# A transformer kernel on one core: shifted attention scores on four row groups, expert weights spread by DMA

## The diff under test

The shifted scores become eight products of 256 columns on 32 rows in place of four of 512 on 64. They are issued together, after the next tile's first half maximum; their first half uses the plain scores' banks. `QZ` halves. The turn of the next tile moves to the end of a tile's work, and two VectorE steps move. In the mixtures, the router weights stay fp32 and SyncE's DMA copies each expert's row to 64 partitions, up to four chunks ahead; the selection products and their copies go. The third chunk's gate and up products are issued before the last tile's output.

```diff
-        QZ = lay(1, [2, 4, P])
+        QN = sb("q_tok_max", [P, 2, 304])
+        QZ = lay(1, [2, 2, P])
...
+            def spread_weights(m):
+                for gq in range(2):
+                    sp.wait_ge(S["wt_evac"], C + 2 * m.m + gq + 1)
+                    for c in range(m.routed):
+                        r = m.r0 + gq * m.routed + c
+                        sp.wait_ge(S["h_ready"], C + r + 1 - WB_SLOTS)
+                        for e in range(2):
+                            sp.dma_start(WB[64 * e:64 * e + 64, r % WB_SLOTS, :],
+                                         WTs[2 * c + e:2 * c + e + 1, gq, :].unsqueeze(1).to_broadcast([1, 64, GT * P])).then_inc(
+                                wb_landed[r % WB_SLOTS], 16)
+
+            for m in moes:
+                spread_weights(m)
...
-                        pool.wait_ge(S["wb_evac"], C + r + 1)
+                        pool.wait_ge(wb_landed[r % WB_SLOTS], 32 * (r // WB_SLOTS + 1))
                         pool.wait_ge(S["down_done"], C + Q - 1)
-                        g.tensor_tensor(H[:, Q % 2, :], HU[:, r % 2, :], WB[:, r % 2, :], ALU.mult).then_inc(S["h_ready"], 1)
+                        g.tensor_tensor(H[:, Q % 2, :], HU[:, r % 2, :], WB[:, r % WB_SLOTS, :], ALU.mult).then_inc(S["h_ready"], 1)
...
-                    s.activation(flat(PTs[:, k, r]), SKQ[:, :], ACT.Exp, scale=ATT_SCALE).then_inc(S["exp_done"], 1)
+                    s.activation(flat(PTs[:, k, r]), [NAT[:, 0:1024], SKQ[:, :]][r], ACT.Exp, scale=ATT_SCALE).then_inc(S["exp_done"], 1)
...
-                def wb(q):
-                    if q % m.chunks == m.routed:
-                        return
-                    r = m.r(q)
-                    act.wait_ge(S["wb_done"], C + r + 1)
-                    act.wait_ge(S["h_ready"], C + r - 1)
-                    s.activation(WB[:, r % 2, :], MK[:, :], ACT.Copy).then_inc(S["wb_evac"], 1)
...
                     for half in range(2):
-                        top = QN[:, k, 64 * half + 32:64 * half + 224].rearrange("p (r x) -> p r x", r=2)[:, :, 0:4]
-                        sc = NAT[:, 1024 * half:1024 * half + 1024].rearrange("p (r j k) -> p r j k", r=2, j=4)
-                        last = v.tensor_reduce(top, sc, AX.X, ALU.max)
-                    last.then_inc(S["max_ready"], 1)
+                        top = QN[:, k, 64 * half + 16:64 * half + 240].rearrange("p (r y) -> p r y", r=2)[:, :, 0:64].rearrange(
+                            "p r (s x) -> p s r x", s=2)[:, :, :, 0:2]
+                        sc = NAT[:, 1024 * half:1024 * half + 1024].rearrange("p (s r j k) -> p s r j k", s=2, r=2, j=2)
+                        v.tensor_reduce(top, sc, AX.X, ALU.max).then_inc(S["max_ready"], 1)
...
-                        for r in range(2):
-                            qx = MX[:, r * P:(r + 1) * P].unsqueeze(1).to_broadcast([P, 4, P])
-                            v.tensor_tensor(QZ[:, r], qx, blk[:, r].unsqueeze(2).to_broadcast([P, 4, P]), ALU.mult).then_inc(S["qz_ready"], 1)
+                        qx = MX[:, 0:2 * P].rearrange("p (r q) -> p r q", r=2).unsqueeze(2).to_broadcast([P, 2, 2, P])
+                        v.tensor_tensor(QZ[:, :], qx, blk[:, :, :].unsqueeze(3).to_broadcast([P, 2, 2, P]), ALU.mult).then_inc(S["qz_ready"], 2)
...
                     q_blocks(T)
+                    if T.has(-2):
+                        norm_o(T, -2)
                     if T.last:
                         next_norm()
+                    if T.has(-3):
+                        new_stats(T, -3)
                     if T.has(3):
                         norm_x(T, 3)
                     if T.has(1):
...
                         stats_group(layer, 1)
                     if T.has(-2):
                         add(T, -2)
-                    if T.has(-1):
-                        norm_o(T, -1)
-                    if T.has(-2):
-                        new_stats(T, -2)
...
-                    steps.mark(v.tensor_copy(W3[:, :, 0:E], w32[:, :, 0:E]))
-                    steps.settle()
-                    steps.mark(v.tensor_tensor(wr1[:, :, 0:E], w32[:, :, 0:E], W3[:, :, 0:E], ALU.subtract))
-                    steps.settle()
-                    steps.mark(v.tensor_copy(W3[:, :, E:2 * E], wr1[:, :, 0:E]))
-                    steps.settle()
-                    steps.mark(v.tensor_tensor(wr2[:, :, 0:E], wr1[:, :, 0:E], W3[:, :, E:2 * E], ALU.subtract))
-                    steps.settle()
-                    v.tensor_copy(W3[:, :, 2 * E:3 * E], wr2[:, :, 0:E]).then_inc(S["w3_ready"], 1)
+                    dve.wait_ge(S["wt_done"], C + n)
+                    v.tensor_tensor(w32[:, :, 0:E], pp[:, :, 0:E], RR[:, :, 0:E], ALU.subtract).then_inc(S["w_ready"], 1)
 
...
-                    pe.wait_ge(S["max_ready"], C + n)
+                    pe.wait_ge(S["max_ready"], C + 2 * n)
+                    pe.wait_ge(S["exp_done"], C + 2 * n - 3)
                     for i in range(4):
                         rows = slice(32 * i, 32 * i + 32)
                         mm(B[i][:, :], QT[rows, k, :], KM[rows, k].rearrange("p j k -> p (j k)"), start=True,
                            stop=True).then_inc(S["s_done"], 1)
 
-                def turn(T):
-
-                    n, k = N0 + T.t, T.k
-                    pe.wait_ge(S["max_ready"], C + n + 1)
-                    after = 2 if T.has(1) else 1
+                def turn(T, off=0):
+
+                    n, k = N0 + T.t + off, (T.k + off) % 2
+                    pe.wait_ge(S["max_ready"], C + 2 * n + 2)
+                    after = 2 if T.has(1 + off) else 1
                     pe.wait_ge(S["q_evac"], C + n + after)
                     pe.wait_ge(S["qn_evac"], C + n + after)
-                    pe.wait_ge(S["xt_evac"], C + n + (3 if T.has(2) else after))
+                    pe.wait_ge(S["xt_evac"], C + n + (3 if T.has(2 + off) else after))
                     for r in range(2):
                         last = tr(MX[:, r * P:(r + 1) * P], QN[:, k, r * P:(r + 1) * P], ident[:, :])
                     last.then_inc(S["qx_done"], 1)
 
-                def shifted(T, r):
+                def shifted(T):
 
                     n, k = N0 + T.t, T.k
-                    pe.wait_ge(S["qz_ready"], C + 2 * n + r + 1)
-                    if r == 0:
-                        pe.wait_ge(S["kl_ready"], C + n + 1)
-                    pe.wait_ge(S["exp_done"], C + 2 * n + r)
-                    for i in range(2):
-                        rows = slice(64 * i, 64 * i + 64)
-                        mm(B[4 + i][:, :], KL[rows, k, r], QZ[rows, r].rearrange("p j q -> p (j q)"), start=True,
-                           stop=True).then_inc(S["skq_done"], 1)
+                    pe.wait_ge(S["kl_ready"], C + n + 1)
+                    pe.wait_ge(S["exp_done"], C + 2 * n)
+                    pe.wait_ge(S["ot_evac"], C + N0 + max(T.t - 1, 0))
+                    pe.wait_ge(S["max_ready"], C + 2 * n + (3 if T.has(1) else 2))
+                    for r in range(2):
+                        pe.wait_ge(S["qz_ready"], C + 2 * n + r + 1)
+                        for i in (0, 2, 1, 3):
+                            rows = slice(32 * i, 32 * i + 32)
+                            last = mm(B[4 * (i % 2) + i // 2][:, 2 * P * r:2 * P * (r + 1)], KL[rows, k, r],
+                                      QZ[rows, r].rearrange("p j q -> p (j q)"), start=True, stop=True)
+                            if r == 1:
+                                last.then_inc(S["skq_done"], 1)
...
                 def body(T):
-                    turn(T)
+                    if T.has(1):
+                        scores(T, 1)
+                    if a == 0 and T.first:
+                        setup_v(0, 0)
                     if T.has(-2):
                         ot(T, -2)
-                    if T.has(1):
-                        scores(T, 1)
-                    shifted(T, 0)
-                    if a == 0 and T.first:
-                        setup_v(0, 0)
+                    if T.has(3):
+                        xt(T, 3)
                     if T.has(-1):
                         pv(T, 0, -1)
                         pv(T, 1, -1)
-                    if T.has(3):
-                        xt(T, 3)
                     if T.has(2):
                         q(T, 2)
+                    shifted(T)
                     if T.last and beside:
                         pe.wait_ge(S["qz_ready"], C + 2 * NT * (a + 1))
                         beside.xt_group(0)
...
                     if a > 0 and T.first:
                         pe.wait_ge(x_new, NT * ATT[a])
                         keep_warm(MY, 4)
-                    shifted(T, 1)
                     if a == 0 and T.first:
                         setup_v(0, 1)
+                    if T.has(1):
+                        turn(T, 1)
...
                         beside.weights_t(0)
+                        beside.gate_up(2)
...
-                def spread(q):
-
```

(106 more changed lines are left out.)

35 lines of the change are left out of this document (7 added, 28 removed).

## The program it belongs to

```python
x = x + attention(layernorm(x), ctx)      # layers 0, 2, 6
#   scores = q k^T / sqrt(8); attn = softmax(scores); out = (attn v) @ Wo
x = x + moe(layernorm(x))                 # layers 1, 5
#   w = top_k(softmax(x @ router))
#   y = shared_mlp(x) + sum_e w[:, e] * ((silu(x @ wg[e]) * (x @ wu[e])) @ wd[e])
```

## Baseline

| | |
|---|---|
| median of 3 runs | 476.96 us (475.05 to 477.69) |
| profiled execution | 474.69 us, span 472.9 us, granted clock 0.893 |
| busy: PE, DVE, ACT, POOL | 400.0, 308.5, 219.1, 189.9 us |
| 22 to 74 us (first attention) | PE 49.03 and DVE 38.65 of 52.00 us, clock 0.99 |
| 320 to 372 us (second mixture) | PE 50.45 and DVE 22.65 of 52.00 us, clock 0.97 |
| 372 to 425 us (third attention) | PE 48.74 and DVE 44.16 of 53.00 us, clock 1.00 |

### Its profile

One profiled execution on the slowest core, in us unless ns is written; L12 is line 12 of the kernel. 1 busy time (PEld: TensorE's weight loads), 2 busy tenths in 40 slices (PEclk: granted clock), 3 DMA queues, 4 the chain that ended last, 5 costly groups with the idle time before them and its releaser, 6 DMA issues.

```text
span 472.9 us, 8751 instructions
## 1 busy us (share of the span) xinstructions
PE 400.0 (85%) x2778; PEld 236.6 (50%) x2778; DVE 308.5 (65%) x839; ACT 219.1 (46%) x464; POOL 189.9 (40%) x366
## 2 busy tenths in 40 slices
PE   6799987899899966945979886689999899978965
PEld 5355544555555445335978333435555545536343
DVE  4478865367788846489654667654254598876853
ACT  2255544444355441683304854244343345544676
POOL 3435634338256528025021255533336555624000
PEclk9599999799999999985989957578999999998965
DMA  6850000000000000000000000000000000000001
GB/s 173 210 117 2 1 1 2 0 1 2 0 1 2 1 3 1 0 0 0 1 1 1 1 2 0 1 0 2 0 1 1 2 0 1 2 1 1 1 1 46
DMA packets 16792, 6.94 MB, mean 15 GB/s; under 512 B 8025, under 2 KB 16622, under 8 KB 16750
## 3 DMA queue, kind: packets, MB, share of 16 engines
q1 hardware_dynamic: 16750, 6.41, 5.4%
HBM read 5.88 MB, written 0.52 MB: 14 GB/s over the span
## 4 chain that ended last, share of the span: by engine, by line
PE 51%; DVE 13%; issue 8%; ACT 6%; POOL 3%; POOLq 0%; DVEq 0%; ACTq 0%
PE bank_skq L1860 7%; PE bank_nat L2015 5%; PE bank_nat L2016 5%; PE bank_nat L1836 4%; PE bank L1877 3%; PE bank L2089 3%; PE bank_skq L2039 3%; PE bank L2039 3%; PE bank_skq L2028 1%; POOL h_rstd L620 1%; PE bank L1900 1%; PE bank L1848 1%; DVE arena L1255 1%; PE bank_nat L2130 1%; DVE chunk_max L1219 1%
## 5 line engine op out<-in xcount | busy, mean ns | idle before, releaser
L741 ACT ACTIVATE arena<-bank_skq 128x1024 f32<-128x1024 f32 x48 | 49.2, 1025 | 64.6 <-PE bank_skq L1860 64.6
L1521 DVE TENSOR_REDUCE q_tok_max<-bank_nat 128x8 f32<-128x1024 f32 x48 | 56.4, 1215 | 8.5 <-PE bank_nat L1836 8.5
L1860 PE MATMUL bank_skq<-arena 64*128 64x512 f32 x192 | 54.2, 641 | 2.3 <-DVE arena L1537 1.5
L579 POOL TENSOR_TENSOR arena<-arena 128x512 f32<-128x512 f32 x24 | 32.2, 1345 | 48.8 <-DVE arena L1664 27.7
L1664 DVE TENSOR_TENSOR arena<-arena,bank_nat 128x512 f32<-128x512 f32 x24 | 16.5, 688 | 44.8 <-ACT arena L829 41.6
L829 ACT ACTIVATE arena<-bank_nat 128x512 f32<-128x512 f32 x28 | 16.7, 596 | 45.2 <-PE bank_nat L2016 45.2
L457 POOL TENSOR_TENSOR var_eps<-mean_var,eps_col 128x1 f32<-128x1 f32 x32 | 6.2, 192 | 73.7 <-DVE mean_var L1064 54.9
L2015 PE MATMUL bank_nat<-xn_group_feat,w_gate 128*128 128x512 f32 x56 | 33.6, 685 | 0.0
L2016 PE MATMUL bank_nat<-xn_group_feat,w_up 128*128 128x512 f32 x56 | 31.1, 638 | 0.0
L1836 PE MATMUL bank_nat<-arena,q_feat 32*128 32x512 f32 x192 | 28.3, 660 | 2.2 <-issue 1.5
L511 POOL TENSOR_TENSOR arena<-k_feat,headmask 128x512 f32<-128x512 f32 x24 | 25.1, 1044 | 11.1 <-PE bank_nat L1836 9.1
(11 more groups left out here) (347 smaller groups left out, 940.6 us busy)
## 6 DMA issues: line engine op xcount, KB each, us to landing
x_res<-in_x_dram SPq DMA_DIRECT2D x2, 256.0 KB, 3.1
ctx_tok<-in_ctx_dram SPq DMA_DIRECT2D x2, 256.0 KB, 3.4
t_nat<-in_L_ffn_w_dram SPq DMA_DIRECT2D x2, 256.0 KB
w_gate<-in_L_ffn_Wg_dram SPq DMA_DIRECT2D x1, 512.0 KB, 4.3
w_up<-in_L_ffn_Wu_dram SPq DMA_DIRECT2D x1, 512.0 KB, 5.1
w_down<-in_L_ffn_Wd_dram SPq DMA_DIRECT2D x1, 512.0 KB, 4.5
w_gate<-in_L_ffn_w_gate_dram SPq DMA_DIRECT2D x1, 256.0 KB, 3.4
w_up<-in_L_ffn_w_up_dram SPq DMA_DIRECT2D x1, 256.0 KB, 3.6
```

What stands on the lines that cost most here:

```text
L579: g.tensor_tensor(H[:, Q % 2, :], HU[:, r % 2, :], WB[:, r % 2, :], ALU.mult).then_inc(S["h_ready"], 1)
L741: s.activation(flat(PTs[:, k, r]), SKQ[:, :], ACT.Exp, scale=ATT_SCALE).then_inc(S["exp_done"], 1)
L1521: last = v.tensor_reduce(top, sc, AX.X, ALU.max)
L1860: mm(B[4 + i][:, :], KL[rows, k, r], QZ[rows, r].rearrange("p j q -> p (j q)"), start=True, stop=True).then_inc(S["skq_done"], 1)
```

## Expected

TensorE was taken as full in attention and expert stages, with a new ring then holding an attention tile at about 5.7 us. Attention -4 and experts -10 us: 476.96 - 14 = 463 us, range 450 to 474.

## On the chip

Slower: a run takes 24.0% more time than it did.

The kernel after takes 591.41 us (588.51 to 592.70), before 477.12 us in the same comparison: a ratio of 1.2397, 95% interval 1.2335 to 1.2459. It is 114 us slower. Some executions of any of these kernels take over 1.5% longer than its fastest one; the ratios leave them out.

What follows compares the result with a forecast made beforehand.

Steps and rivals of the forecast that it cites:

- the transfers' price: Expert stages: the first transfer's landing, about 3 us where a product and a copy stood, costs the second mixture about 1.5 us.
- the first landing: Second mixture: landing of the first router-weight transfer, about 3 us, priced by a 256 KB load from memory (3.1 us).
- The rival: Mixtures: a chunk's two copies go one behind the other, 6.2 us against TensorE's 2.8; about 545 us, one chance in six.
- the sign: Attention stages: 6 us gained over the tiles, 2 us given back by late first shifted scores; net -4 us, a gain.
- the ring: Attention tile: half maximum, shifted scores, output product, transposes back, next turn, multiplies, normalisation, next half maximum; about 5.7 us.
- The mixtures' gain: Expert stages: 24 spreading products at 0.32 us are 7.7 us; with opening-gap gains and the landing's loss, net -10 us.
- a net 2.5: Mixtures besides the spreading products: about 4 us gained by router chain and third chunk's products, about 1.5 us lost to landing.
- 1.5 us of loss: Second mixture: cost of the first transfer's landing, about 3 us, where a product and a copy stood.
- the third chunk's earlier products: First mixture's opening gap: these products and the shorter router chain together worth about 4 us, at an estimate.

## Review

### Why the prediction was wrong

**The main cause.** The kernel went from 477.12 to 591.41 us, and 463 had been forecast. The 48 DMA copies that spread a router-weight row to 64 partitions each took 4.75 us for 128 KB (27.6 GB/s), 9.5 us per chunk of experts where a chunk's work on TensorE took 3.13 us. A chunk then came every 8.4 us in the second mixture. A copy reads one SBUF partition 64 times. When only the source was changed, the copies got fast: with each row on 16 partitions 0.60 us a copy and on 8 partitions 1.18 us, and 459.72 to 471.54 us for the kernel; with the rows read from device memory 0.60 us a copy and 459.75 us in one run. The 2 KB packets, the bytes and the written partitions were the same each time, so neither packets nor destination is the cause. With the attention part alone, and no such copies, the kernel took 480.34 us, 3.8 us over the kernel before. The Trainium skill, page "SBUF — State Buffer", section "Door 1: The DMA port swizzle", measures 27.6 GB/s for transfers that touch only partitions 0 to 3, one port; by that figure, as a limit on the reading side too, a copy would take an estimated 4.75 us, and the trace agrees. It also points to a limit that several partitions share, and not to one of each partition: where a copy followed another inside rows 0 to 3, which lie on four neighbouring partitions, the rate stayed at 28 GB/s, and where the copy of row 3 ended beside the start of that of row 4 it rose to 80 GB/s (again 80 and 69 GB/s between rows 7 and 8 and rows 11 and 12). No run moves the rows to other partitions to confirm it.

**The step that failed: the transfers' price.** The forecast charged the spreading only with the first landing, about 3 us, as for a 256 KB load from device memory (1.5 us in the sum), and set the slow copies aside as a rival at one chance in six. They cost about 132 us: 591.41 against the 459.75 of the same kernel with its rows read from device memory. No row of the kernel before had a DMA that reads one partition again and again; a load from memory into many partitions was the wrong row to price it by. The rival named the right place. Its time, 545 us, rested on the same wrong row (3.1 us for 256 KB, here 128 KB took 4.75), so it was 46 us short. With the transfers as cheap as the forecast had them, the kernel does come out near 463 us (459.75 in one run with rows from device memory), but that is partly luck: the attention part lost 3.8 us where 4 were to be gained, and the mixtures gained about 21 where 10 were forecast.

**The attention part: right that little would come, wrong on the sign and the ring.** The forecast took 1.1 us of TensorE work per tile away and had a tile held at 5.7 us by a new ring (a chain of waits that leads back to the same step of the next tile), for a net 4 us gained. The work did go: TensorE was busy for 5.11 us of a tile, where it had been for all 5.95. But a tile took 6.04 us, and the attention part alone cost 3.8 us (480.34 against 476.58, ratio 1.0107, 1.0067 to 1.0146). The missed ring: VectorE now normalises the output of two tiles back after the head multiplies of this tile; TensorE turns it, ScalarE copies it, and the product with the values waits for the copy (2.31 us from multiplies to product, 3.73 us on to the next multiplies). The forecast's ring had neither that turn and copy nor the values product in it. With the output's turn put behind that product, a tile took 5.55 us and the kernel 474.60. The ring says why nothing was gained, not where 3.8 us were lost. In the trace of the attention part alone the three attentions took 0.9 us less than before from first to last head multiply, and 6.0 us more passed across the first mixture (65.3 against 59.3 us). About 3 of these passed from 90 to 102 us, where TensorE was granted 0.76 of its clock and 1.00 before. What lowered it stays open.

**The mixtures' gain: the right mechanism, half its size.** The forecast gave 0.32 us per selection product and 10 us in all. With the source cured it was about 21 us (459.75 in one run, against 480.34 with the attention part alone). A chunk fell by 0.52 us, from 3.13 to 2.61: the selection product's issue was 0.32, and about 0.2 more went with it from the spacing of its fp32 neighbours. Times 24 that is 12.5 us, where the forecast had 7.7. The rest, about 8 us where the forecast had a net 2.5, is not split cleanly. Part is the clock: before, TensorE waited 1.15 us at the selection product at 319.80 us while the router's softmax ran and went on at half clock, and the second mixture's stretch was granted 0.94; with rows from memory it was granted 1.00, 40.5 us against 54.2. In the first mixture part of the 21 us is the 0.76 clock that the kernel with the attention part alone was granted from 90 to 102 us; with rows from memory it was 1.00 there. Against that stands a longer opening of the second mixture, 12.7 us against 8.7 from the first gate product to the first multiply, of which the forecast allowed 1.5 us of loss; some 1.5 us of it are this kernel's own store to device memory ahead of the first copy. How much the third chunk's earlier products gave was not measured alone.

### What to carry to other kernels

Price a DMA by a transfer with the same source layout, not by its bytes: a broadcast that reads one SBUF partition 64 times went at 27.6 GB/s, the same bytes from 8 partitions at 100, from 16 or from device memory at about 200. Compare the rate needed before moving work off an engine: 256 KB per 3.13 us is 84 GB/s. And when a step is moved later on one engine, follow what waits for it round to the same step of the next tile; 1.1 us less work per tile left a tile at 6.04 us (5.95 before), because a chain of short hops through three engines closed at that.

### What the runs showed of the hardware that was not expected

The busy share of the DMA engines does not tell their rate: 0.84 and 0.85 of the engines' time went to 29 and 31 GB/s in the mixtures after, and 0.84 to 205 GB/s when the rows lay on 16 partitions. With rows on 8 partitions the share was 0.46 at 100 GB/s. The Trainium skill, page "DMA: Bandwidth & Descriptors", section "Why a DMA increments its semaphore by 16 and not by 1", has a DMA use the largest number of engines up to 16 that divides the slowest dimension of both its sides; for 8 source partitions and 64 written ones that is 8 of 16, and the halved share agrees.

Copies that read one partition each, one behind the other, seem to share a limit in fours of neighbouring partitions. A change from one of four to the next left the stream at 27 to 29 GB/s, and at a change of fours it rose to 69 to 100 GB/s for a microsecond or two.
